# A fused LoRA layer and expert MLP: GpSimd's chunk loads wait for free tiles only, down bias first, the sort in five pieces, the tail in space of its own

## The chip, the cores and the metric

The kernel runs on one core of one Trainium2 chip. The metric is the device time of one execution in microseconds, from the first to the last thing that the core does. A profiled execution gives a trace of every instruction and transfer; its times are what the rows below show.

## What is computed

The input `x` has 32 samples of 128 rows and 512 columns, and each sample has 8 condition values. Two layers follow each other, each with a residual sum. Cut to what matters:

```python
def _L0_cond_ref(x, w, W_base, b_base, As, Bs):
    out = jnp.einsum('btc,oc->bto', x, W_base) + b_base
    h = jnp.einsum('btc,erc->bter', x, As)
    lora = jnp.einsum('bter,eor,be->bto', h, Bs, w)
    return out + lora * SCALING                     # SCALING = 2

def _L1_cond_ref(x, opcode_onehot, W_up, b_up, W_gate, b_gate, W_down, b_down):
    expert = jnp.argmax(opcode_onehot, axis=-1)     # one of 8 experts per sample
    up = jnp.einsum('bsd,bhd->bsh', x, W_up[expert]) + b_up[expert][:, None, :]
    gate = jnp.einsum('bsd,bhd->bsh', x, W_gate[expert]) + b_gate[expert][:, None, :]
    hidden = jax.nn.silu(up) * gate                 # 1024 columns
    return jnp.einsum('bsh,bdh->bsd', hidden, W_down[expert]) + b_down[expert][:, None, :]

x = x + _L0_cond_ref(x, cond_8, ...)
x = x + _L1_cond_ref(x, cond_8, ...)
```

All is float32. The second layer uses the expert with the largest condition value of the sample; one expert's up, gate and down weights are 6 MB.

## The kernel before, in words

**Split operands.** Every float32 operand of a product is split into a high part (a copy in TensorE's rounded float32 format, made by ScalarE) and a low part (whole minus high, made by VectorE at the helper `subtract`, L721). A product is then three matmuls: high x high, high x low, low x high (`product`, L938 to L940).

**First stage, eight groups of four samples.** Group `g` has 72 matmuls of 128x128 by 128x512: 12 for the low-rank part (`low_part`), 48 for the base weights, 12 for the expansion of the low-rank part. Between the first 12 and the last 12 lies a chain over three engines: VectorE scales the low-rank product (`low`, L759), ScalarE makes `low_hi` (L442), VectorE `low_lo`. Then VectorE adds bias and `x` (L775) and transposes the rows in blocks (`turn`, L748). ScalarE stores the result in column layout (`x1_scratch`), SyncE stores the turned rows (`nat_scratch`, L242), which are the residual of the second layer. Group 0 is the head: its weights come in five pieces (`l0_piece`), alternating with the four column blocks of `x`, and 11 warm matmuls on zeros (`WARM`) run until they have landed.

**The sort.** VectorE orders the samples by expert, so that samples of one expert follow each other; such a row of samples is a run. The work is some 60 tiny instructions on one partition that depend on each other (`sort_samples`, `make_table`). It ends in a `table` in SBUF: the sample of each step, a word of flags per step, the expert and the first step of each run. With these inputs there are eight runs with 5, 4, 6, 6, 2, 2, 5 and 2 samples, which begin at steps 0, 5, 9, 15, 21, 23, 25 and 30. SyncE and GpSimd wait for the whole table (`table_ready`) before they load a weight or a bias.

**Weights.** An expert's weights are 12 chunks of 512 KB: 8 for up and gate (`UG`), 4 for down. They land in raw tiles (`raw`, six chunks, and `raw_late`, six) and are converted to `w_hi` (ScalarE, L536) and `w_lo` (VectorE, L721) when the old run has used its chunk for the last time. The chunks of the first run are loaded by SyncE during the first stage, two in each group, in a ring of four tiles, and are converted by `first_run_high` (L437) and `weight_low`.

**GpSimd's loop.** GpSimd loads for all other runs. In iteration `r` it loads the gate and up bias of run `r+1` and its 8 first chunks, then the 4 down chunks of run `r`, then the down bias of run `r`. A chunk load waits until the tile's last content is converted (`wait_converted`), and until the chunk two places before has landed (`wait_landed`), so two chunks at most are open.

**Second stage, 32 steps.** Step `s` has 48 matmuls for sample `s` (four quarters: up and gate of each half of the hidden columns) and 24 for the down product of sample `s-2`. ScalarE seeds the four PSUM banks with the biases (L488), takes silu (L518); VectorE multiplies up and gate (`gated`, L815) and turns the hidden tile (L822); SyncE stores it and loads it back in the layout in which it is the stationary operand. ScalarE splits it (`hidden_high`, L504), and VectorE seeds the down bank with residual plus down bias (`seed_down`, L803), makes the low part (`hidden_low`, L829) and, where a run begins, converts the run's down chunks. ScalarE copies the finished down product (`finish`, L524) and SyncE stores it. At the tail the split of hidden 30 writes the same tile as all before it (`hid_hi`), which the down product of 29 reads.

Engines work through their own instructions in order; between engines only semaphores order the work. The second stage's steps 4 to 29 are a hardware loop of two steps.

Of the kernel before, what the change touches and what calls it, by code (L numbers as in the profile page):

```python
# [50 lines left out]
WARM = 11  # L51
# [12 lines left out]
T_LEN = T_START + E  # L64
# [3 lines left out]
def program(nc, x_t, cond_row, cond_t, l0_w, l0_b, l1_w, l1_b, out):  # L68
# [5 lines left out]
    with ExitStack() as ctx:  # L74
# [31 lines left out]
        one = place("one", 8)  # L106
        x1_0 = place("x1_0", D)
# [27 lines left out]
        wide = [place(f"wide{n}", B * E, offset=raw_at + 4 * n * B * E, parts=1) for n in range(2)]  # L135
# [17 lines left out]
        hid_hi, hid_lo = over(xs_at + 4 * 4 * D, "hid_split", [H, H], F32R)  # L153

# [7 lines left out]
        l0_loaded = [sem(f"l0_loaded{n}") for n in range(KD + 1)]  # L162
# [30 lines left out]
        def l0_piece(n):  # L193

            return slice(n * L0C, min((n + 1) * L0C, L0W))
# [22 lines left out]
        def _(sp):  # L218
            sp.dma_start(l0_raw[:, l0_piece(0)], l0_w[:, l0_piece(0)]).then_inc(l0_loaded[0], 16)
            for k in range(KD):  # L220

                sp.dma_start(xk(xg[0], k), xk(x_t[0], k)).then_inc(x_first[k], 16)
                sp.dma_start(l0_raw[:, l0_piece(k + 1)], l0_w[:, l0_piece(k + 1)]).then_inc(l0_loaded[k + 1], 16)
# [69 lines left out]
            def step(s, n, start=None, ahead_ends=False):  # L293
# [4 lines left out]
                if not ahead_ends:  # L298
# [13 lines left out]
            sp.wait_ge(base_done, G * KD)  # L312
            sp.wait_ge(nat_stored, 16 * NQ * G)
# [19 lines left out]
        def _(pool):  # L333
# [22 lines left out]
            def wait_landed(c, run):  # L356

                pool.wait_ge(raw_loaded[c], run * 16)

            pool.wait_ge(table_ready, 1)  # L360
            pool.wait_ge(turn_done, 3 * GS)
            first = entry(pool, T_EXPERT, 0, E - 1)
            load_bias(first, 0)
            load_bias_down(first, 0)
            runs = entry(pool, T_RUNS, 0, E)
            with pool.If(runs > 1):
# [14 lines left out]
                for c in range(EARLY, UG):  # L381
                    wait_converted(c, 0)
                    wait_landed(c - 2, 1)
                    load_chunk(expert, c)
                wait_landed(UG - 2, 1)
# [687 lines left out]
```

## Time and profile before

| | |
|---|---|
| timed runs | 690.28, 690.52, 690.83 us; median 690.52 |
| profiled execution | 691.89 us, span 690.1 us, mean granted TensorE clock 0.987 |
| TensorE busy | 666.6 us, 2,891 matmuls (11 of them warm) |
| VectorE, ScalarE, GpSimd busy | 366.9, 300.4 and 54.0 us |
| moved | 146.49 MB, mean 212 GB/s |
| chunk transfers | 512 KB each, median 4.7 us (`raw`) and 5.3 us (`raw_late`) from issue to landing |
| transfers of one sample | `x1` 256 KB in, residual 256 KB in, hidden 512 KB out and 4 x 128 KB in, result 256 KB out |

How to read it: the span is the time from the first to the last instruction of the trace. A timeline row is a start, a duration (both us), the engine, the line of the kernel, the operation with what it writes and reads, how many, and in square brackets how long the engine sat idle before it and who released it. The record of a pipelined matmul is longer than the distance to the next one; the distance between starts is the rate.

### The profile page before, as it was taken

The page shows a single profiled execution, that of the slowest core. Times are in us where ns is not written, and L with a number is a line of the kernel's source. Part 1 is how long each engine was busy: PE and PEld are TensorE (multiplying, and loading weights), DVE is VectorE, ACT ScalarE, POOL GpSimd, SP SyncE. Part 2 cuts the span into 40 slices and gives each one's busy share as a digit, 9 for nine tenths or more (in the row PEclk, how much of TensorE's full clock was granted, in tenths as well). Part 3 has the DMA queues.
Part 4 walks back from the last instruction along what each step waited for, and adds up shares of the span by engine and source line. Part 5 has one row for each costly group of instructions (what it writes and reads, how often), then busy time and mean ns, then how long its engine had stood idle before and what let it go on. Part 6 is the DMA issues. An engine that isn't in the chain of part 4 may idle for free.

```text
span 690.1 us, 11250 instructions
## 1 busy us (share of the span) xinstructions
PE 666.6 (97%) x2891; PEld 545.9 (79%) x2891; DVE 366.9 (53%) x500; ACT 300.4 (44%) x432; POOL 54.0 (8%) x109
## 2 busy tenths in 40 slices
PE   8999999999999999999999999999999979699978
PEld 5777878878888888888888888888888768588866
DVE  5868586643337364636335544337477471535632
ACT  5114143323346356435336444346476542436422
POOL 0000000001002100110001110001111211100000
PEclk9999999999999999999999999999999999899997
DMA  8178888759767956893347873357889697663240
GB/s 275 62 220 262 289 293 267 220 151 302 257 206 254 268 178 214 253 302 128 106 160 227 246 254 119 119 173 250 250 293 299 232 322 248 205 205 107 98 146 31
DMA packets 78275, 146.49 MB, mean 212 GB/s; under 512 B 7089, under 2 KB 42930, under 8 KB 76338
## 3 DMA queue, kind: packets, MB, share of 16 engines
q1 hardware_dynamic: 59040, 82.86, 38.5%
q0 software_dynamic: 13888, 54.53, 24.2%
q10 hardware_dynamic: 5330, 8.93, 3.8%
q14 instruction: 14, 0.11, 0.1%
q8 instruction: 3, 0.05, 0.0%
HBM read 104.35 MB, written 41.94 MB: 212 GB/s over the span
## 4 chain that ended last, share of the span: by engine, by line
PE 66%; DMA 20%; DVE 5%; issue 4%; SPq 2%; POOLq 1%; ACT 1%; DVEq 0%; ACTq 0%; POOL 0%
PE bank L938 22%; PE bank L940 22%; PE bank L939 22%; DMA raw<-l_w 10%; DMA raw_late<-l_w 5%; DMA x_scratch<-xg 3%; DMA l_raw<-l_w 1%; DVE xg L775 1%; DMA nat_scratch<-turned 1%; SPq L242 1%; DMA bias<-l_b 1%; DVE turned L748 1%; DVE w_lo L721 1%; DVE x_lo L721 0%; POOLq L214 0%
## 5 line engine op out<-in xcount | busy, mean ns | idle before, releaser
L488 ACT ACTIVATE bank<-bias 128x512 f32 (+1 forms) x128 | 76.6, 599 | 112.8 <-DVE hidden L815 82.4
L938 PE MATMUL bank<-w_hi,hid_split 128*128 128x512 f32 x248 | 99.5, 401 | 13.8 <-DVE w_lo L721 13.8
L940 PE MATMUL bank<-w_hi,x_split_odd 128*128 128x512 f32 x264 | 102.7, 389 | 0.0
L938 PE MATMUL bank<-w_hi,x_split_even 128*128 128x512 f32 x264 | 102.7, 389 | 0.0
L939 PE MATMUL bank<-w_lo,x_split_even 128*128 128x512 f32 x264 | 102.7, 389 | 0.0
L938 PE MATMUL bank<-w_hi,x_split_odd 128*128 128x512 f32 x256 | 99.7, 389 | 1.2 <-DVE x_split_odd L721 1.2
L815 DVE TENSOR_TENSOR hidden<-bank,early 128x512 f32<-128x512 f32 x64 | 44.2, 690 | 105.0 <-PE bank L940 105.0
L939 PE MATMUL bank<-w_lo,x_split_odd 128*128 128x512 f32 x256 | 99.6, 389 | 0.0
L940 PE MATMUL bank<-w_hi,x_split_even 128*128 128x512 f32 x256 | 99.6, 389 | 0.0
L939 PE MATMUL bank<-w_lo,hid_split 128*128 128x512 f32 x248 | 99.0, 399 | 0.0
L940 PE MATMUL bank<-w_hi,hid_split 128*128 128x512 f32 x248 | 98.8, 399 | 0.0
L721 DVE TENSOR_TENSOR w_lo<-raw,w_hi 128x1024 fp32r<-128x1024 f32 x54 | 63.6, 1210 | 36.4 <-ACT w_hi L536 21.0
L504 ACT ACTIVATE hid_split<-late 128x1024 fp32r<-128x1024 f32 x31 | 32.9, 1062 | 108.3 <-PE bank L940 102.1
L938 PEld LDWEIGHTS bank<-w_hi,hid_split 128*128 128x128 f32 x248 | 48.2, 194 | 25.2 <-DVE w_lo L721 10.7
L803 DVE TENSOR_TENSOR bank<-row,bias 128x512 f32<-128x512 f32 x32 | 22.4, 699 | 79.9 <-DMA bias<-l_b 32.5
L938 PE MATMUL bank<-x_hi,l_hi 128*128 128x512 f32 x160 | 62.3, 390 | 0.8 <-DVE x_lo L721 0.8
L940 PE MATMUL bank<-x_hi,l_lo 128*128 128x512 f32 x160 | 62.3, 389 | 0.0
L939 PE MATMUL bank<-x_lo,l_hi 128*128 128x512 f32 x160 | 62.2, 389 | 0.0
L518 ACT ACTIVATE early<-bank 128x512 f32<-128x512 f32 x64 | 37.9, 592 | 52.1 <-PE bank L940 52.1
L829 DVE TENSOR_TENSOR hid_split<-late,hid_split 128x1024 fp32r<-128x1024 f32 x31 | 37.9, 1222 | 40.4 <-ACT hid_split L504 40.4
L939 PEld LDWEIGHTS bank<-w_lo,x_split_even 128*128 128x128 f32 x264 | 49.5, 188 | 10.4
L940 PEld LDWEIGHTS bank<-w_hi,x_split_odd 128*128 128x128 f32 x264 | 49.5, 188 | 10.3
(101 smaller groups left out, 869.4 us busy)
## 6 DMA issues: line engine op xcount, KB each, us to landing
raw<-l_w POOLq DMA_DIRECT2D x42, 512.0 KB, 4.7
raw_late<-l_w POOLq DMA_DIRECT2D x42, 512.0 KB, 5.3
late<-hid_scratch SPq DMA_DIRECT2D x124, 128.0 KB, 3.2
nat_scratch<-turned SPq DMA_DIRECT2D x32, 256.0 KB, 4.7
bias<-l_b POOLq DMA_DIRECT2D x8, 1024.0 KB, 5.9
row<-nat_scratch SPq DMA_DIRECT2D x32, 256.0 KB, 3.1
hid_scratch<-late SPq DMA_DIRECT2D x16, 512.0 KB, 3.6
hid_scratch<-late_odd SPq DMA_DIRECT2D x16, 512.0 KB, 2.7
```

The lines of the kernel that those rows point to most:

```text
L242: sp.dma_start(nat_dram[bass.ds(g * GS, GS), :, :, i].rearrange("s j b n -> b (s j) n"), turned[i * QUAD:(i + 1) * QUAD, :].rearrange("b ( ...
L488: nc.scalar.activation(q_ps[q][:, :], bias[:, bass.ds((run % 2) * BIAS + q * N, N)], ACT.Copy).then_inc(q_seeded, 1)
L504: nc.scalar.activation(hid_hi[:, :].rearrange("p (k i a) -> p i k a", k=KH, i=NQ), hid_t[:, :].rearrange("p (i k a) -> p i k a", k=KH, i=N ...
L518: nc.scalar.activation(act_up[:, :], q_ps[2 * half][:, :], ACT.Silu).then_inc(silu_ready, 1)
L721: return nc.vector.tensor_tensor(lo, whole, hi.bitcast(F32), ALU.subtract)
L748: nc.vector.transpose(turned[:, sample].rearrange("p (j k a) -> p k j a", j=NQ, k=KD), xg[n][:, sample].rearrange("p (k j b) -> p k j b", ...
L803: nc.vector.tensor_tensor(d_ps[n][:, :].rearrange("t (k i a) -> t k i a", k=KD, i=NQ), resid[:, :].rearrange("t (i k a) -> t k i a", k=KD, ...
L815: nc.vector.tensor_tensor(hidden[:, :], q_ps[2 * half + 1][:, :], act_up[:, :], ALU.mult).then_inc(h_ready, 1)
L829: nc.vector.tensor_tensor(hid_lo[:, :].rearrange(by_quad, k=KH, i=NQ), hid_t[:, :].rearrange("p (i k a) -> p i k a", k=KH, i=NQ), hid_hi[: ...
L938: nc.tensor.matmul(dst, still_hi, moving_hi, start=first and not onto, stop=False, skip_group_check=onto)
L939: nc.tensor.matmul(dst, still_hi, moving_lo, start=False, stop=False, skip_group_check=onto)
L940: return nc.tensor.matmul(dst, still_lo, moving_hi, start=False, stop=last, skip_group_check=onto)
```

## The change

The parts, as they stand in the code:

1. GpSimd: `wait_landed` is gone from all chunk loads. In the loop the down bias of run `r` is issued at the head of the iteration, behind a wait on `h_ready`. The wait for the turned rows (`nat_stored`) stands only ahead of the fifth chunk of run 1, whose tile they share.
2. The sort: `sort_samples` and `make_table` become five pieces, `first_expert` behind group 0's turn and four more behind the turns of groups 1 to 4. The expert of the first run has a table entry of its own (`T_FIRST`) and is announced first (`table_ready` 1), the rest later (`table_ready` 2).
3. SyncE: no wait for the table ahead of the first store; the turned rows of the last group are stored behind the load of sample 2. VectorE no longer waits for that store ahead of turning hidden 0.
4. The head: 10 warm matmuls; the first weight piece is the 128 columns of the low-rank part alone; the first block of `x` is loaded by ScalarE's queue; the first three matmuls each wait for their own operands.
5. The tail: the splits of hidden 30 and 31 have tiles of their own (`tail_hi`, `tail_lo`) over the raw chunks.

```diff
-WARM = 11
+WARM = 10
+T_FIRST = T_START + E
...
-            return slice(n * L0C, min((n + 1) * L0C, L0W))
+            if n < 2:
+                return slice(0, ER) if n == 0 else slice(ER, L0C)
+            return slice((n - 1) * L0C, min(n * L0C, L0W))
...
-            sp.wait_ge(table_ready, 1)
-            first = entry(sp, T_EXPERT, 0, E - 1)
-            for g in range(G):
+            for g in range(G - 1):
                 store_turned(g)
                 if g + XB < G:
                     load_x(g + XB, g % XB, g // XB + 1)
+                if g == 0:
+                    sp.wait_ge(table_ready, 1)
+                    first = entry(sp, T_FIRST, 0, E - 1)
...
             sp.wait_ge(base_done, G * KD)
+            sp.wait_ge(table_ready, 2)
+            sp.wait_ge(x1_loaded[1], 16)
+            sp.wait_ge(x1_lo_ready, 1)
+            load_x1(2, 0)
+            store_turned(G - 1)
             sp.wait_ge(nat_stored, 16 * NQ * G)
...
                 pool.wait_ge(x1_loaded[1], 16)
-                pool.wait_ge(nat_stored, 16 * NQ * G)
                 pool.wait_ge(x1_stored[2], 16 * 2)
                 pool.wait_ge(bias_loaded, 16)
                 for c in range(EARLY):
+                    if c == FIRST_RING:
+                        pool.wait_ge(nat_stored, 16 * NQ * G)
                     wait_converted(c, 0)
-                    if c >= 2:
-                        wait_landed(c - 2, 1)
                     load_chunk(expert, c)
...
                     start = pool.value_load(table[0:1, bass.ds(r + T_START, 1)], min_val=1, max_val=B)
+                    start_before = pool.value_load(table[0:1, bass.ds(r + (T_START - 1), 1)], min_val=0, max_val=B)
+                    expert = entry(pool, T_EXPERT, r, E - 1)
+                    pool.wait_ge(h_ready, start_before * 2 + 3)
+                    pool.wait_ge(bias_down_loaded, r * 16)
+                    load_bias_down(expert, (r % 2) * BIAS)
...
                         for c in range(UG):
                             wait_converted(c, start)
-                            if c >= 2:
-                                wait_landed(c - 2, r + 1)
                             load_chunk(expert, c)
-                        wait_landed(UG - 2, r + 1)
-                        wait_landed(UG - 1, r + 1)
                     expert = entry(pool, T_EXPERT, r, E - 1)
-                    start_before = pool.value_load(table[0:1, bass.ds(r + (T_START - 1), 1)], min_val=0, max_val=B)
                     for c in range(UG, CHUNKS):
                         wait_converted(c, start_before)
-                        if c >= UG + 2:
-                            wait_landed(c - 2, r)
                         load_chunk(expert, c)
-                    pool.wait_ge(bias_down_loaded, r * 16)
-                    load_bias_down(expert, (r % 2) * BIAS)
...
+            act.dma_start(xk(xg[0], 0), xk(x_t[0], 0)).then_inc(x_first[0], 16)
             act.wait_ge(one_ready, 1)
...
-            def last_hidden_high():
-
-                act.wait_ge(hid_loaded, B * 16 * NQ)
+            def tail_hidden_high(s, n, turned_rows):
+
+                act.wait_ge(hid_loaded, s * 16 * NQ + 16 * NQ)
+                act.wait_ge(early_ready, B * EARLY)
...
-            hidden_high(B - 2)
+            tail_hidden_high(B - 2, 0, hid_t)
             finish(B - 3, 1)
...
-            group(0, 0, first=True)
+            group(0, 0, first=True, sorting=first_expert)
             for g in range(1, G - 1):
-                group(g, g % XB, weights=(2 * g - 2, 2 * g - 1))
+                group(g, g % XB, weights=(2 * g - 2, 2 * g - 1),
+                      sorting={1: sort_samples, 2: find_runs, 3: make_words, 4: make_run_table}.get(g))
...
                 if start == 0:
 
                     dve.wait_ge(x1_stored[1], 16 * 4)
-                    dve.wait_ge(nat_stored, 16 * NQ * G)
...
+                def first_low_part():
+                    into = low_ps[:, :].rearrange("p (s t) -> p s t", s=GS)
+                    pe.wait_ge(l0_hi_ready, 1)
+                    pe.wait_ge(x_hi_ready, 1)
+                    nc.tensor.matmul(into, l0_hi[:, 0:ER], xk(x_hi, 0), start=True, stop=False)
```

GpSimd at the end of its loop's iteration, before: the last two down chunks of run `r` with what each waits for, and the down bias behind them.

```order
L339 ISA [waits raw_loaded8]
L339 DMA raw_late<-l_w 128x1024
L354 REGISTER_ALU
L339 ISA [waits raw_loaded9,down_ready]
L339 DMA raw_late<-l_w 128x1024
L349 ISA [waits bias_down_loaded]
L349 ISA
L349 DMA bias<-l_b 128x512
```

And at the head of the iteration, now: the down bias of run `r`, and then the wait ahead of the biases and chunks of run `r+1`.

```order
L402 REGISTER_ALU [waits h_ready]
L365 ISA [waits bias_down_loaded]
L365 ISA
L365 DMA bias<-l_b 128x512
L404 REGISTER_ALU
L404 COMPARE_AND_BRANCH
L220 ISA
L220 TENSOR_LOAD table
L220 ISA x2
L406 REGISTER_ALU
L407 REGISTER_ALU [waits q_seeded]
```

The down bias (128x512) moved from the last place of the iteration to the first; no load names a landing (`raw_loaded`) any more.

VectorE ahead of the first `low` (L759), before: the end of the sort, then the chain of group 0.

```order
L673 MAX sort_rows<-sort_rows 1x8 [waits table_step]
L674 MATCH_REPLACE sort_rows<-sort_rows 1x32 [waits table_step]
L759 TENSOR_TENSOR low<-bank,lora_w 128x512 [waits low_done,table_step]
L721 TENSOR_TENSOR low_lo<-low,low_hi 128x512 [waits low_hi_ready]
L721 TENSOR_TENSOR x_lo<-xg_62,x_hi 128x4x128 [waits x_hi_ready] x4
```

The same place now, where `low` is at L776.

```order
L740 TENSOR_TENSOR l_lo<-l_raw,l_hi 128x512 [waits l0_hi_ready]
L808 TENSOR_SCALAR lora_w<-lora_w 128x32 [waits lora_w_loaded]
L776 TENSOR_TENSOR low<-bank,lora_w 128x512 [waits low_done,base_b_loaded,lora_w_loaded]
L740 TENSOR_TENSOR low_lo<-low,low_hi 128x512 [waits low_hi_ready]
L740 TENSOR_TENSOR x_lo<-xg_62,x_hi 128x4x128 [waits x_hi_ready] x4
```

`low` follows the head's splits directly; the sort's instructions stand behind the turns of groups 0 to 4.

## Rows read from the trace of the kernel before

**Rows 1.** Section 1 of the page, TensorE: busy us, share of the span, instructions.
```profile
PE 666.6 (97%) x2891; PEld 545.9 (79%) x2891; DVE 366.9 (53%) x500; ACT 300.4 (44%) x432; POOL 54.0 (8%) x109
```

**Rows 2.** Waits, TensorE: waiter, released by: us in total, times, longest us.
```profile
PE bank L938 <- DVE w_lo L721: 13.8, 3, 5.8
PE bank L938 <- DVE low_lo L721: 2.8, 4, 1.2
...
PE bank L938 <- DVE x_split_odd L721: 1.2, 1, 1.2
```

**Rows 3.** Timeline of TensorE around stop A.
```profile
550.87 0.39 PE L939 MATMUL bank<-w_lo,x_split_odd 128*128 128x512 f32 x1
551.10 0.39 PE L940 MATMUL bank<-w_hi,x_split_odd 128*128 128x512 f32 x1
555.52 0.53 PE L938 MATMUL bank<-w_hi,hid_split 128*128 128x512 f32 x1 [4.04 <-DVE w_lo L721]
...
559.51 0.39 PE L939 MATMUL bank<-w_lo,hid_split 128*128 128x512 f32 x1
```

**Rows 4.** Windows: length; busy us of PE, PEld, DVE, ACT, POOL; clock, DMA share, GB/s.
```profile
60.00:140.00 80.00, 79.32 (x350) 65.37 (x349) 53.08 (x75) 24.93 (x35) 1.21 (x2) 1.00 0.82 265
480.00:560.00 80.00, 75.96 (x329) 62.41 (x328) 52.31 (x58) 46.97 (x64) 13.71 (x27) 0.98 0.86 275
556.00:558.00 2.00, 2.00 (x7) 1.52 (x6) 2.00 (x3) 0.00 (x0) 0.43 (x1) 0.50 0.98 346
560.00:565.00 5.00, 5.00 (x24) 4.14 (x23) 2.59 (x5) 3.43 (x6) 0.86 (x2) 1.00 1.03 371
```

**Rows 5.** Timeline of TensorE, stop B.
```profile
589.65 0.39 PE L940 MATMUL bank<-w_hi,x_split_odd 128*128 128x512 f32 x1
...
600.27 0.40 PE L939 MATMUL bank<-w_lo,hid_split 128*128 128x512 f32 x1
```

**Rows 6.** Timeline of TensorE, the tail.
```profile
668.55 0.39 PE L940 MATMUL bank<-w_hi,hid_split 128*128 128x512 f32 x1
...
678.91 0.39 PE L940 MATMUL bank<-w_hi,hid_split 128*128 128x512 f32 x1
```

**Rows 7.** Timeline of TensorE, the first real matmul.
```profile
7.17 0.47 PE L938 MATMUL bank<-x_hi,l_hi 128*128 128x512 f32 x1 [0.78 <-DVE x_lo L721]
```

**Rows 8.** Timeline of VectorE, the seeds of the down product at stops A and B.
```profile
552.51 0.70 DVE L803 TENSOR_TENSOR bank<-row,bias 128x512 f32<-128x512 f32 x1 [5.84 <-DMA bias<-l_b]
...
592.83 0.70 DVE L803 TENSOR_TENSOR bank<-row,bias 128x512 f32<-128x512 f32 x1 [17.47 <-DMA bias<-l_b]
```

**Rows 9.** Timeline of GpSimd, iteration of stop B: first down chunks, then the down bias.
```profile
580.44 1.19 POOL L339 DMA_DIRECT2D raw_late<-l_w  x2 [6.50 <-issue]
...
588.10 0.54 POOL L349 DMA_DIRECT2D bias<-l_b  x1 [0.25 <-issue]
```

**Rows 10.** Timeline of ScalarE, the fourth down chunk at stops A and B.
```profile
551.71 1.06 ACT L536 ACTIVATE w_hi<-raw_late 128x1024 fp32r<-128x1024 f32 x1 [1.63 <-DMA raw_late<-l_w]
...
592.02 1.06 ACT L536 ACTIVATE w_hi<-raw_late 128x1024 fp32r<-128x1024 f32 x1 [1.69 <-DMA raw_late<-l_w]
```

**Rows 11.** Timeline of ScalarE and VectorE at the tail.
```profile
669.04 1.06 ACT L504 ACTIVATE hid_split<-late 128x1024 fp32r<-128x1024 f32 x1 [7.62 <-PE bank L940]
670.00 0.58 ACT L524 ACTIVATE row<-bank 128x512 f32<-128x512 f32 x1
671.55 4.63 DVE L721 TENSOR_TENSOR w_lo<-raw_late,w_hi 128x1024 fp32r<-128x1024 f32 x4 [0.20 <-ACT w_hi L536]
```

**Rows 12.** Windows of VectorE: length, busy us, clock, DMA share, GB/s.
```profile
26.50:35.00 8.50, 7.21 (x38) 1.00 0.33 123
```

**Rows 13.** Timeline of VectorE, the first low.
```profile
19.36 0.69 DVE L759 TENSOR_TENSOR low<-bank,lora_w 128x512 f32<-128x512 f32 x1
```

**Rows 14.** Hidden scratch by tile, whole run; then 495 to 560 us.
```profile
DMA to landing us min/median/max: 2.5/3.2/9.4
DMA to landing us min/median/max: 2.8/4.9/7.1
```

More of the change, by code:

```diff
@@ L63 @@
 T_START = T_RUNS + 1
-T_LEN = T_START + E
+T_FIRST = T_START + E
+T_LEN = T_FIRST + 1
 WORD_MAX = 256 * E - 1
@@ L106, in program @@
         one = place("one", 8)
+        x1_0_at = at[0]
         x1_0 = place("x1_0", D)
@@ L133, in program @@
         warm = place("warm", N, BF16, offset=w_lo_at)
-        wide = [place(f"wide{n}", B * E, offset=raw_at + 4 * n * B * E, parts=1) for n in range(2)]
+        wide = [place(f"wide{n}", B * E, offset=x1_0_at + 4 * n * B * E, parts=1) for n in range(2)]
         cond = place("cond", B * E, offset=hidden_at, parts=1)
@@ L297, in step @@
                     load_hidden(s - 1, 1 - n, hid_t, start != 1)
-                if not ahead_ends:
+                if not ahead_ends and start != 0:
                     sp.wait_ge(x1_lo_ready, s + 1)
@@ L662, in sort_samples @@
                 then(nc.vector.tensor_copy(first8, spare[:, 0:1]))
+                then(nc.vector.tensor_scalar(key[:, 0:1], first8, -1.0, float(E), ALU.mult, ALU.add))
+                then(nc.vector.tensor_copy(sort_rows_i[0:1, 2 * B:2 * B + 1], key[:, 0:1]))
+                nc.vector.tensor_single_scalar(table[0:1, T_FIRST:T_FIRST + 1], sort_rows_i[0:1, 2 * B:2 * B + 1], E - 1, ALU.bitwise_and)\
+                  .then_inc(table_ready, 1)
+            def sort_samples():
                 then(nc.vector.tensor_tensor(spare, spare, first8.to_broadcast([1, B]), ALU.subtract))
@@ L674, in sort_samples, with find_runs @@
                     then(nc.vector.match_replace(left[(n + 1) % 2], top, left[n % 2], -1e9))
-            def make_table():
+            keys_i, behind_i = sort_rows_i[0:1, 2 * B:3 * B], sort_rows_i[0:1, 3 * B:4 * B]
+            behind, changed, run, shifted, after = ordered, key, other, spare, cond[0:1, 0:B]
+            def find_runs():
+                dve.wait_ge(table_ready, 1)
                 then(nc.vector.tensor_scalar(spare, ordered, -1.0, None, ALU.mult))
-                keys_i, behind_i = sort_rows_i[0:1, 2 * B:3 * B], sort_rows_i[0:1, 3 * B:4 * B]
                 then(nc.vector.tensor_copy(keys_i, spare))
@@ L683, in make_table @@
                 then(nc.vector.tensor_single_scalar(behind_i, keys_i, 5, ALU.arith_shift_right))
-                behind, changed, run, shifted, after = ordered, key, other, spare, cond[0:1, 0:B]
                 then(nc.vector.tensor_copy(behind, behind_i))
@@ L749, in turn, with group @@
                                         xg[n][:, sample].rearrange("p (k j b) -> p k j b", k=KD, j=NQ)).then_inc(turn_done, 1)
-            def group(g, n, weights=None, first=False, last=False):
-                if first:
-                    sort_samples()
+            def group(g, n, weights=None, first=False, last=False, sorting=None):
                 dve.wait_ge(low_done, g + 1)
@@ L777, in group @@
                       .then_inc(x1_made, 1)
-                if first:
-                    make_table()
                 turn(g, n)
+                if sorting is not None:
+                    sorting()
                 if weights is not None:
@@ L948, in low_part @@
                         got.then_inc(low_done, 1)
+                def first_low_part():
[3 more added lines that the diff above has]
+                    nc.tensor.matmul(into, l0_hi[:, 0:ER], xk(x_hi, 0), start=True, stop=False)
+                    pe.wait_ge(l0_lo_ready, 1)
+                    nc.tensor.matmul(into, l0_lo[:, 0:ER], xk(x_hi, 0), start=False, stop=False)
+                    pe.wait_ge(x_lo_ready, 1)
+                    nc.tensor.matmul(into, l0_hi[:, 0:ER], xk(x_lo, 0), start=False, stop=False)
                 if not first:
@@ L956, in group @@
                 for k in range(KD):
-                    if first:
-                        pe.wait_ge(l0_lo_ready, k + 1)
+                    if first and k > 0:
                         pe.wait_ge(x_lo_ready, k + 1)
+                        pe.wait_ge(l0_lo_ready, k + 2)
                         low_part(k)
+                    elif first:
+                        first_low_part()
+                        pe.wait_ge(l0_lo_ready, 2)
                     for m in range(KD):
```

66 lines of the change are left out of this document (35 added, 31 removed).

## The prediction, made before the changed kernel ran

> **What bounds the kernel now.** I read the page first: TensorE is busy for 666.6 of 690.1 us [rows 1]. The 2,880 real matmuls (32 samples x 72, and 8 groups x 72) follow each other at 0.227 us, as two neighbours show [rows 3], so they need 653 us at full rate, and the change touches none of them. All that it can win is the other 37 us of the span. The waits of TensorE say where these are: three stops behind `w_lo`, 13.8 us together, four behind `low_lo`, 2.8 us, one behind `x_split_odd`, 1.2 us [rows 2]. Then I read the starts of the matmuls around each stop. A record is 0.39 us long at a pitch of 0.227, so a stop costs 0.16 us more than its wait row says, and the matmul after it takes about 0.1 us longer. By starts, with 0.227 taken off per step:
>
> - Stop A: from 551.10 to 559.51 there are 11 steps, 8.41 - 2.50 = **5.9 us**. 4.2 us of it is standing still [rows 3]; the rest is the matmuls after it, issued every 0.43 us, where the granted clock was 0.50, the 1.2 GHz level [rows 4].
> - Stop B: 589.65 to 600.27, 11 steps: 10.62 - 2.50 = **8.1 us** [rows 5].
> - Tail: 668.55 to 678.91, 15 steps: 10.36 - 3.41 = **6.95 us** [rows 6]. The three waits sum to 13.8, A and B have 4.0 and 5.8 of it, so TensorE stood for 4.0 + 0.16 here and lost 2.8 to the low clock.
> - The four `low_lo` stops, at 21, 38, 56 and 89 us: 2.8 + 4 x 0.26 = **3.9 us**. The `x_split_odd` stop at 153: 1.2 + 0.26 = **1.5 us** [rows 2].
> - Head: the first real matmul starts at 7.17 us [rows 7]. What then remains, 37 - 26.3 - 7.2 = 3.5 us, lies behind the last matmul and stays.
>
> **Stops A and B: down bias first.** VectorE seeds the down product of a sample by adding residual and down bias, and behind that it converts the run's down chunks. Before both stops it sat at exactly this add, for 5.84 and 17.47 us, until the bias landed [rows 8]. The bias was the last thing that GpSimd issued in its iteration, at 588.10 for B, behind four down chunks that began at 580.44 [rows 9], and those stood behind eight chunks of a run that is needed much later. The change puts the bias at the head of the iteration, behind a wait on `h_ready`. For B that is passed when sample 24 is through its first half. Counting back from 551.33 by the pitch, step 25 starts at 540.4, step 24 at 524.1, its first half ends near 530; for A it is two steps earlier, near 497. What is late next? The down chunks. ScalarE finished the fourth at 552.8 and 593.1 [rows 10]; VectorE needs 1.2 us behind it (4.63 for four [rows 11]), which makes 554.0 and 594.3. TensorE, had it not stopped at 551.33 and 589.88, would reach the fourth chunk 18 matmuls later, at 555.4 and 594.0. So even with chunks no earlier both stops shrink to 0.3 us or less. And they come earlier: without the landing waits the four go out as soon as their tiles are free and GpSimd is past the eight, some 20 to 30 us before 540 and 580. I take the whole 5.9 + 8.1 = **14.0 us**; bounds 8 (some standing and some low clock stay) and 14.0.
>
> Behind the new `h_ready` wait stand the next run's bias and its eight chunks. They wait for `q_seeded` anyway, which with runs of two samples or more comes later, so the new wait costs 0.
>
> **Sort in pieces, table in two steps.** Before, 24 small VectorE instructions lie ahead of the first `low`, and 38 behind the first group, from 26.5 to 35 us [rows 12]. `low` of group 0 could start at 18.05 (48 matmuls after 7.17) and started at 19.36 [rows 13]: the stop at 21. The second block delays `low` of group 1: the stop at 38. SyncE waits for the table ahead of its first store and first chunk, so the chunk stream starts at 42 us and not near 30. The stops at 56 and 89 inherit that, since late chunks are converted ahead of the next `low`. After: nothing ahead of the first `low`; 11 instructions behind turn 0; then 12, 18, 8 and 12 in groups 1 to 4. At 8.5 / 38 = 0.22 us each the largest piece takes 4.0 us. A group lasts 72 x 0.227 = 16.3 us and VectorE was busy for 53.08 of 80 us in this stretch, 10.8 per group [rows 4], so 1.5 us of slack remain in the worst group. I take all four stops as gone, **3.9 us**; bounds 0 and 3.9.
>
> **Start of step 1.** VectorE held the split of sample 1 behind its first turn, which waited for the store of the turned rows: the stop behind `x_split_odd` [rows 2]. That wait goes, and the last turned store goes out behind the sample loads and no longer shares the engines with them. **1.5 us**; bounds 0 and 1.5. The price: residual 0 and the store of hidden 0 queue on SyncE behind that store, some 5 us. Hidden 0 is needed two steps after it was made (22 us), which leaves about 3 us.
>
> **Head.** One warm matmul less, a first weight piece of 64 KB, and the first x block on ScalarE's queue. The ten warm matmuls end their issue at about 5.8 us, the floor, 1.4 under 7.17. But the base columns must land and be split before the fourth matmul, and they are still the second transfer on SyncE. Bounds 0 and 1.4; I take **0.9**, nearer the floor.
>
> **Tail.** Before, ScalarE split hidden 30 (669.04) and copied result 29 (670.00) ahead of the down chunks, both behind TensorE's last use; VectorE's first part came at 671.55 [rows 11]. After, the split has space of its own and runs earlier, but the copy still stands ahead of the chunks. So one ScalarE pitch goes, 670.00 - 669.04 = **1.0 us**, and the standing falls from 4.15 to about 3.2 us. After 4.2 us of standing the clock was low, after the 1.4 of the stop at 153 it was not; 3.2 is nearer the former, so I keep the 2.8 us. Bounds 0 and 3.8.
>
> **Sum.** 14.0 + 3.9 + 1.5 + 0.9 + 1.0 = 21.3 us. The profiled execution took 691.89 us, 1.8 around its span of 690.1; it becomes 670.6, with a span of 668.8. The median of the timed runs is 690.52, 1.4 under the profiled one, so **669.2 us** is the forecast of the median.
>
> **Rivals.**
> - *The clock holds in the tail*: 669.2 - 2.8 = 666.4. For it: 3.2 us of standing lies between a case with and one without a fall. Chance 0.2.
> - *The first stage gives nothing*: the pieces make `low` late again, or the chunk stream stays bound by transfers (DMA share 0.82 over 60 to 140 [rows 4]). The 3.9 and half of the head are missing: 673.5. Against it: the stream starts 12 us earlier. Chance 0.12.
> - *Transfers take a part back*: without landing waits up to twelve chunks and a bias, 7.3 MB, are queued at a run change. A sample moves 1.75 MB of its own per 16.3 us, 107 GB/s. Over 36 us both want 310 GB/s; from 480 to 560 the engines gave 275 at a share of 0.86 [rows 4]. A stop of 2 to 4 us at one or two of the dense run changes gives 671 to 677. Chance 0.15.
> - *Slower*, one mechanism: per-sample transfers of SyncE's queue wait behind queued chunks at every run change. Hidden transfers landed in 4.9 us in the busy stretch, 3.2 over the run [rows 14]. The split of a hidden tile takes 2.3 us from a step's start and is used 10.9 us in; with the result copy and the seed between them about 7 us are free. It decides from 21.3 / 7 = 3.0 us of stop per run change, so landings have to be 10 us late seven times; at 3.5 us each the time is 669.2 + 24.5 = 693.7. Against it: at 560 to 565 us all queues together moved 371 GB/s, with SyncE's among them [rows 4]. Chance 0.05.
> - *GpSimd does not get ahead*, because its issues block with more than the three open transfers that the trace shows: the bias is first all the same, and the time is the forecast's. No case of its own.
>
> The Trainium skill bears on the slower rival in "DMA: Bandwidth & Descriptors", section "Queues, rings and completion order": an engine takes turns between queues packet by packet, but a completion increment lands only after every earlier write of that DMA engine, across its queues. By the first half nothing is lost; by the second the completions of SyncE's transfers are dragged along by chunk writes, which is that rival's mechanism. The 4.9 against 3.2 us agree with a mild form of it.
>
> **Numbers.** Forecast (667.5 to 671) 0.44, tail clock 0.2, first stage 0.12, partial 0.15, slower 0.05, better than all of these 0.04. The range 665.3 to 676.5 takes in the tail clock, the bounds of the head, the missing first stage and most of the partial case. A measurement of this kernel can tell about 0.2% (1.4 us) from no change: faster 0.94, within it 0.02, slower 0.04.
>
> **What would show it.** TensorE waits behind `w_lo` once, for some 3 us, and no more near 545 and 580 us; VectorE's add waits for no bias; the four waits behind `low_lo` and the one behind `x_split_odd` are gone; the first matmul on x starts near 5.8 us; GpSimd issues without gaps for landings. It is wrong if new stops stand behind hidden or sample splits or seeded banks at run changes, or if the `low_lo` stops stay.

## The result and the profile after

| | before | changed |
|---|---|---|
| timed runs, same chip | 690.4 us (689.06 to 690.83, 4 runs) | 682.94 us (682.51 to 683.09, 4 runs) |
| span of the profiled execution | 690.1 us | 681.4 us |
| lost by TensorE between its matmuls | 25.7 us | 17.9 us |

The ratio is 0.9875, with a 95% interval from 0.9848 to 0.9902: faster by 1.2%. The forecast was 669.2 us, with a range up to 676.5, so the time lies 13.7 us above it and outside the range. The last row of the table is the sum, over all neighbours among the 2,880 real matmuls, of the time between two starts less 0.227 us.

Section 1 of the changed kernel's page, its row of granted clock, and its rows of chunk loads (number, size, median us from issue to landing):

```profile
PE 662.7 (97%) x2890; PEld 544.7 (80%) x2890; DVE 366.5 (54%) x504; ACT 299.3 (44%) x433; POOL 54.0 (8%) x109
...
PEclk9999999999699999999999999999999999999998
...
raw<-l_w POOLq DMA_DIRECT2D x42, 512.0 KB, 5.6
raw_late<-l_w POOLq DMA_DIRECT2D x42, 512.0 KB, 9.2
```

Busy time tells almost nothing here (662.7 beside the 666.6 of [rows 1]). The clock row does: one slice is low, the eleventh of 40, at 170 to 187 us, far from stops A and B. And a chunk now takes 5.6 and 9.2 us from issue to landing, where it took 4.7 and 5.3. The waits of TensorE and the second row of VectorE's, changed kernel:

```profile
PE bank L954 <- DVE hid_split L848: 9.3, 2, 9.1
PE bank L954 <- DVE w_lo L740: 3.5, 1, 3.5
...
DVE bank L822 <- DMA row<-nat_scratch: 82.1, 15, 10.3
```

Against [rows 2] everything that was to go is gone: `low_lo` and `x_split_odd` have no row, and `w_lo` stands once, in the tail. In their place is one wait of 9.1 us for the split of a hidden tile. The starts of TensorE's matmuls show where:

```profile
170.07 0.39 PE L956 MATMUL bank<-w_hi,x_split_even 128*128 128x512 f32 x1
179.56 0.79 PE L954 MATMUL bank<-w_hi,hid_split 128*128 128x512 f32 x1 [9.10 <-DVE hid_split L848]
180.15 0.63 PE L955 MATMUL bank<-w_lo,hid_split 128*128 128x512 f32 x1
180.58 0.63 PE L956 MATMUL bank<-w_hi,hid_split 128*128 128x512 f32 x1
```

This is the first down product, of sample 0, in step 2. TensorE stands for 179.56 - 170.07 = 9.49 us, and the matmuls after it start every 0.43 us until 185.6. Summed by starts, the stop costs 12.2 us. The windows (length; busy us of PE, PEld, DVE, ACT, POOL; clock, DMA share, GB/s) show what the chip did meanwhile:

```profile
165.00:170.00 5.00, 5.00 (x24) 4.14 (x23) 0.00 (x0) 0.00 (x0) 0.54 (x1) 1.00 1.01 415
170.00:175.00 5.00, 0.46 (x3) 0.04 (x1) 0.00 (x0) 0.00 (x0) 0.00 (x0) 1.00 1.06 319
175.00:180.00 5.00, 0.44 (x1) 0.44 (x2) 1.88 (x3) 2.69 (x4) 0.00 (x0) 0.53 0.45 146
```

Between 165 and 175 us VectorE and ScalarE do nothing at all, while the 16 DMA engines are full at 319 to 415 GB/s; from 170 us TensorE stands too. They wait for transfers. The chain of waits names them (start, us, what):

```profile
146.52 0.43 SPq L252
...
148.72 10.10 DMA nat_scratch<-turned
...
159.97 6.94 DMA hid_scratch<-late
...
168.24 8.73 DMA late<-hid_scratch
177.00 1.06 ACT hid_split L512
178.08 1.24 DVE hid_split L848
179.32 0.24 issue
179.56 0.79 PE bank L954
```

One megabyte of turned rows, then the store of hidden 0, then its load, one behind the other on SyncE. GpSimd's chunk loads of run 1 stand beside them. Its timeline, changed kernel:

```profile
145.85 2.32 POOL L355 DMA_DIRECT2D raw<-l_w  x4 [82.21 <-DMA early<-x_scratch]
159.45 0.53 POOL L355 DMA_DIRECT2D raw<-l_w  x1 [11.29 <-DMA nat_scratch<-turned]
160.06 0.53 POOL L361 DMA_DIRECT2D bias<-l_b  x1
160.72 0.53 POOL L355 DMA_DIRECT2D raw<-l_w  x1
161.31 1.12 POOL L355 DMA_DIRECT2D raw_late<-l_w  x2
```

There are two bursts: four chunks while the turned rows are stored, and four more with a bias (2 MB in 3 us of issue) exactly when hidden 0 goes out. In the kernel before, the same eight chunks went out one or two at a time from 152.74 to 177.69 us; hidden 0 was stored from 155.39 and split by ScalarE at 168.59, and VectorE was done with it at 170.92, 5.0 us before TensorE came for it at 175.97. Those rows of before, SyncE, ScalarE and VectorE:

```profile
155.39 0.33 SPq L282 DMA_DIRECT2D hid_scratch<-late  x1
163.50 1.84 SPq L291 DMA_DIRECT2D late<-hid_scratch  x4
...
168.59 1.06 ACT L504 ACTIVATE hid_split<-late 128x1024 fp32r<-128x1024 f32 x1 [1.89 <-DMA late<-hid_scratch]
...
169.69 1.23 DVE L829 TENSOR_TENSOR hid_split<-late,hid_split 128x1024 fp32r<-128x1024 f32 x1 [1.89 <-ACT hid_split L504]
```

Two changes meet in this place: the later turned store on SyncE, and the chunk loads of GpSimd, which have lost their landing waits and, for the first four, the wait for the turned rows. The experiments take them apart.

### The profile page after: what moved, and what is told of

The parts are those of the page before. It is cut to its first block, busy times and chain, and to the rows that moved or that the text cites. A ratio compares the mean times of both kernels' runs of the same rounds, so it can differ in the third digit from the quotient of the medians.

```text
span 681.4 us, 11224 instructions
## 1 busy us (share of the span) xinstructions
PE 662.7 (97%) x2890; PEld 544.7 (80%) x2890; DVE 366.5 (54%) x504; ACT 299.3 (44%) x433; POOL 54.0 (8%) x109
## 4 chain that ended last, share of the span: by engine, by line
PE 91%; DMA 5%; DVE 1%; SPq 1%; ACT 1%; issue 0%; ACTq 0%
PE bank L954 31%; PE bank L955 30%; PE bank L956 30%; DMA nat_scratch<-turned 1%; DMA late<-hid_scratch 1%; DMA hid_scratch<-late 1%; DMA xg<-x_t 1%; DMA x_scratch<-xg 0%; DVE xg L792 0%; DMA early<-x_scratch 0%; SPq L252 0%; DVE w_lo L740 0%; DVE hid_split L848 0%; SPq L302 0%; ACT w_hi L545 0%
## 5 line engine op out<-in xcount | busy, mean ns | idle before, releaser
L954 PE MATMUL bank<-w_hi,hid_split 128*128 128x512 f32 x240 | 94.8, 395 | 9.3 <-DVE hid_split L848 9.3
L954 PE MATMUL bank<-w_hi,x_split_even 128*128 128x512 f32 x256 | 99.6, 389 | 0.0
L955 PE MATMUL bank<-w_lo,x_split_even 128*128 128x512 f32 x256 | 99.6, 389 | 0.0
L954 PE MATMUL bank<-w_hi,x_split_odd 128*128 128x512 f32 x256 | 99.6, 389 | 0.0
L956 PE MATMUL bank<-w_hi,x_split_odd 128*128 128x512 f32 x256 | 99.6, 389 | 0.0
L956 PE MATMUL bank<-w_hi,x_split_even 128*128 128x512 f32 x256 | 99.6, 389 | 0.0
L955 PE MATMUL bank<-w_lo,hid_split 128*128 128x512 f32 x240 | 94.5, 394 | 0.0
L956 PE MATMUL bank<-w_hi,hid_split 128*128 128x512 f32 x240 | 94.3, 393 | 0.0
L822 DVE TENSOR_TENSOR bank<-row,bias 128x512 f32<-128x512 f32 x32 | 22.4, 699 | 94.3 <-DMA row<-nat_scratch 82.1
L954 PEld LDWEIGHTS bank<-w_hi,hid_split 128*128 128x128 f32 x240 | 45.7, 190 | 19.7 <-issue 10.2
L956 PEld LDWEIGHTS bank<-w_hi,x_split_even 128*128 128x128 f32 x256 | 48.0, 188 | 10.0
L956 PEld LDWEIGHTS bank<-w_hi,x_split_odd 128*128 128x128 f32 x256 | 48.0, 188 | 10.0
L955 PEld LDWEIGHTS bank<-w_lo,x_split_odd 128*128 128x128 f32 x256 | 48.0, 188 | 10.0
```

What stands on the lines that cost most here:

```text
L822: nc.vector.tensor_tensor(d_ps[n][:, :].rearrange("t (k i a) -> t k i a", k=KD, i=NQ), resid[:, :].rearrange("t (i k a) -> t k i a", k=KD, ...
L954: nc.tensor.matmul(dst, still_hi, moving_hi, start=first and not onto, stop=False, skip_group_check=onto)
L955: nc.tensor.matmul(dst, still_hi, moving_lo, start=False, stop=False, skip_group_check=onto)
L956: return nc.tensor.matmul(dst, still_lo, moving_hi, start=False, stop=last, skip_group_check=onto)
```

## The experiments

Each ratio is against the kernel before on the same chip (692.29, 692.91 and 693.29 us in the three series). What is quoted was written before the run.

### The down bias first, and nothing else

The kernel before, with the bias at the head of GpSimd's iteration; the landing waits stay.

```diff
+                    pool.wait_ge(h_ready, start_before * 2 + 3)
+                    pool.wait_ge(bias_down_loaded, r * 16)
+                    load_bias_down(expert, (r % 2) * BIAS)
...
-                    pool.wait_ge(bias_down_loaded, r * 16)
-                    load_bias_down(expert, (r % 2) * BIAS)
```

> The kernel before with one edit: the down bias of run r at the head of GpSimd's iteration; landing waits stay. If the bias alone made stops A and B: both gone, 690.5 - 14.0 = 676.5 us, the other stops as before. If late down chunks made them just as much: VectorE then waits on the fourth down chunk, at least half of the 14 us stays, 683 us or more.

Measured: 685.16 us, ratio 0.9912 [0.9876, 0.9948], as the second expectation has it. Stop A is gone, stop B is not. TensorE, ScalarE and VectorE of this kernel at B:

```profile
586.91 0.50 PE L940 MATMUL bank<-w_hi,hid_split 128*128 128x512 f32 x1 [2.87 <-DVE w_lo L723]
...
584.54 1.06 ACT L538 ACTIVATE w_hi<-raw_late 128x1024 fp32r<-128x1024 f32 x1 [9.80 <-DMA raw_late<-l_w]
...
591.72 1.06 ACT L538 ACTIVATE w_hi<-raw_late 128x1024 fp32r<-128x1024 f32 x1 [1.59 <-PE bank L942]
...
585.63 1.23 DVE L723 TENSOR_TENSOR w_lo<-raw_late,w_hi 128x1024 fp32r<-128x1024 f32 x1 [10.11 <-ACT w_hi L538]
```

By starts B costs 7.9 us here, where it was 8.1. VectorE no longer waits for a bias but for ScalarE, and ScalarE for the chunks, 9.80 us for the first down chunk. That one is converted at 584.54, beside 584.84 in the kernel before, and the fourth at 591.72, beside 592.02 in [rows 10]: the chunk stream kept its absolute time, while TensorE, with A's loss gone, came to its first down chunk at 583.65 and not at 589.65 [rows 5].

### No landing waits, and the bias still last

The kernel before without `wait_landed` in GpSimd's loop; run 1's chunks keep it.

```diff
-                            if c >= 2:
-                                wait_landed(c - 2, r + 1)
                             load_chunk(expert, c)
-                        wait_landed(UG - 2, r + 1)
-                        wait_landed(UG - 1, r + 1)
...
-                        if c >= UG + 2:
-                            wait_landed(c - 2, r)
```

> The kernel before without the landing waits inside GpSimd's loop (they stay for run 1); the down bias is still the last transfer of the iteration. If the place of the bias is the cause of stops A and B: it still queues behind twelve chunks and a bias, and at least half of the 14 us stays, 683 us or more. If the landing waits were the cause (everything of the iteration, the bias too, was issued late because of them): the bias is issued near 525 and 558 us and lands in time, both stops are gone or under 1 us, 676.5 us.

Measured: 677.33 us, ratio 0.9784 [0.9751, 0.9817]. TensorE's waits in this kernel:

```profile
PE bank L932 <- DVE w_lo L715: 4.0, 1, 4.0
PE bank L932 <- DVE low_lo L715: 3.6, 4, 1.2
```

The one `w_lo` row left is the tail; A and B are both gone, though the bias is still behind the chunks. It now goes out at 521.96 and 554.60 us, with the chunks ahead of it. So the landing waits were the cause of B, and the bias was only the last in the queue that they delayed; for A either edit is enough by itself. This part alone, with no other edit, gains more than the whole change does (ratio 0.9784 beside 0.9875).

### The sort in pieces, and nothing else

The kernel before with the five pieces and the early first expert, as in part 2 of the change's diff.

> The kernel before with the sort in five pieces and the early first expert, nothing else. By the prediction's step the four stops behind low_lo go, 3.9 us, 686.6 us. By its rival (the pieces make later low chains late) stops behind low_lo stay in groups 2 to 4, 689 us or more.

Measured: 685.44 us, ratio 0.989 [0.9852, 0.9928]. All four `low_lo` waits are gone; `x_split_odd` stays, and so does `w_lo`, three times (stops A and B and the tail) for 13.2 us. The gain is larger than the 3.9 us expected, 7.5 us by the medians and 5.9 by the spans (690.1 and 684.2). By starts stop A costs 4.2 us here, with a small one behind it counted in, and the tail 5.7, where they were 5.9 and 6.9; B costs 9.2 and not 8.1. No run shows why A, B and the tail shifted.

### The landing waits back in the changed kernel

```diff
                     wait_converted(c, 0)
+                    if c >= 2:
+                        wait_landed(c - 2, 1)
                     load_chunk(expert, c)
```

and likewise at all other chunk loads.

> The changed kernel with all landing waits back, nothing else. Contention theory (GpSimd's chunk bursts hold up the store and the load of hidden 0): the stop at 170 us (about 12 us with its low clock) shrinks to under 2 us, 671 to 673 us. Order theory (the last turned store now stands ahead of hidden 0 on SyncE's queue, and that alone costs the time): the stop stays at 8 us or more, 680 us or more. Both expect no stop at 545 and 580 us.

Measured: 685.28 us, ratio 0.9903 [0.9868, 0.9937]. Stop B is back, which neither theory had expected (2.91 us at 585.84, 1.29 at 594.58 and 1.82 at 597.14, the clock low after the first; 7.4 us by starts), and the stop behind hidden 0 is shorter but there: 6.48 us from 169.47, 8.4 by starts where it was 12.2. With two open chunks at most, the new order on SyncE, with chunks still beside the turned store, is thus enough for most of the stop. TensorE in this kernel:

```profile
175.95 0.79 PE L969 MATMUL bank<-w_hi,hid_split 128*128 128x512 f32 x1 [6.09 <-DVE hid_split L863]
```

### The turned store back in its old place

```diff
-            for g in range(G - 1):
+            for g in range(G):
                 store_turned(g)
...
-            store_turned(G - 1)
```

> The changed kernel with SyncE's store of the last group's turned rows back in its old place, ahead of the loads of the second stage. Order theory: the stop at 170 us is gone, 670.7 us plus 0 to 1.5 us for a later sample 1. Contention theory: the bursts of GpSimd still meet the store and load of hidden 0, and a stop of 5 us or more stays, 676 us or more.

Measured: 674.71 us, ratio 0.9772 [0.973, 0.9815]. Hidden 0 goes out at 149.82 us, 10.2 us earlier than in the changed kernel, and the stop shrinks to 3.52 us (169.69 to 173.21), 3.4 by starts. Neither theory had this: the old order takes away most of the stop, and the bursts alone keep the rest. From store to split hidden 0 now takes 20.8 us. TensorE in this kernel:

```profile
173.21 0.49 PE L953 MATMUL bank<-w_hi,hid_split 128*128 128x512 f32 x1 [3.13 <-DVE hid_split L847]
```

### Run 1's chunks behind hidden 0

The changed kernel; GpSimd waits for the load of hidden 0 before it sends any chunk of run 1.

```diff
                 pool.wait_ge(x1_stored[2], 16 * 2)
+                pool.wait_ge(hid_loaded, 16 * NQ)
```

> The changed kernel, but GpSimd starts on the chunks of run 1 only when hidden 0 has been loaded back; SyncE's order stays as changed. Contention theory: store of turned rows lands near 155 us, hidden 0 near 164 us, no stop at 170 us, 670.7 us. Order theory: store and two transfers in a row are too long even without chunks beside them, a stop of 5 us or more stays, 676 us or more.

Measured: 671.21 us, ratio 0.972 [0.9675, 0.9764], span 668.3 us. The stop is gone, with the new order on SyncE kept. SyncE and ScalarE of this kernel:

```profile
154.60 0.43 SPq L293 DMA_DIRECT2D hid_scratch<-late  x1
158.42 1.75 SPq L302 DMA_DIRECT2D late<-hid_scratch  x4
...
162.66 1.06 ACT L513 ACTIVATE hid_split<-late 128x1024 fp32r<-128x1024 f32 x1 [2.16 <-DMA late<-hid_scratch]
```

Store and load take 3.8 and 4.2 us, 8.1 together, beside 17.0 in the changed kernel. The span that the prediction gave, 668.8 us, is within 0.5 us of this kernel's: nearly all that the forecast missed is this one place. The wait moves the chunks beside hidden 1, though, whose down product starts 0.04 us late at 186.12: nothing is to spare there.

### Hidden 0's store ahead of the turned store

```diff
             load_x1(2, 0)
+            store_turned_hidden(0, 0)
             store_turned(G - 1)
```

(and left out in step 0). The bursts stay.

> The changed kernel with one more move on SyncE: the store of hidden 0 goes ahead of the last turned store; GpSimd's burst stays. If the length of SyncE's row of transfers ahead of hidden 0 is what counts: the stop at 170 us is under 2 us, 671 to 673 us. If the burst beside the transfers is enough by itself: hidden 0 is still late by 3 us or more, as it was with the old order, 674 us or more.

Measured: 679.3 us, ratio 0.9816 [0.9784, 0.9848]. Hidden 0 is issued at 149.89 us, and still the stop is 7.19 us long: SyncE's next instruction after the turned rows is the residual, which waits until they have landed at 160.89, so the load of hidden 0 starts at 161.31, in the middle of the second burst, and is there only at 174.38.

### Which burst it is

Two kernels, each with one burst moved. In the first, the second burst waits for hidden 0:

```diff
                         pool.wait_ge(nat_stored, 16 * NQ * G)
+                        pool.wait_ge(hid_loaded, 16 * NQ)
```

> The changed kernel, with one wait added: where run 1's chunk loads begin, GpSimd sends the first four and then waits for hidden 0's load (instead of for the last turned store) before it sends the rest with the down bias. So the first burst (four chunks issued at 145.9 us) stays beside the last turned store, and the second (159.5 to 162.4 us) no longer runs beside hidden 0's store and load. Theory one, that the second burst is what lengthens hidden 0's round trip: store about 3 us and load about 4 us instead of 6.9 and 8.7, ScalarE's split some 6 to 8 us earlier, TensorE's stop behind hidden 0's split at most 2 us and its clock stays up; span about 671, time about 673. Theory two, that the first burst does the harm through the turned store (landed 13 us after its first issue): the stop stays over 5 us, the clock falls, span 677 or more.

Measured: 672.59 us, ratio 0.9695 [0.963, 0.9761]. SyncE and ScalarE:

```profile
159.42 0.43 SPq L293 DMA_DIRECT2D hid_scratch<-late  x1
163.20 1.75 SPq L302 DMA_DIRECT2D late<-hid_scratch  x4
...
167.35 1.06 ACT L513 ACTIVATE hid_split<-late 128x1024 fp32r<-128x1024 f32 x1 [6.74 <-DMA late<-hid_scratch]
```

Hidden 0 goes out as late as in the changed kernel (159.42 beside 159.97), and is in time: 7.9 us from store to split, and one start 0.04 us late at 169.66. The burst, now at 168 to 171 us, meets hidden 1 instead, whose split comes at 183.15 and stops TensorE for 2.13 us at 186.14. The other kernel lets the first burst wait for the turned store, so all eight chunks go out together:

```diff
                 pool.wait_ge(x1_stored[2], 16 * 2)
+                pool.wait_ge(nat_stored, 16 * NQ * G)
                 pool.wait_ge(bias_loaded, 16)
                 for c in range(EARLY):
-                    if c == FIRST_RING:
-                        pool.wait_ge(nat_stored, 16 * NQ * G)
```

> The changed kernel, with GpSimd's wait for the last turned store moved from ahead of run 1's fifth chunk to ahead of its first. So nothing of GpSimd runs beside the turned store, and all eight chunks with the down bias go out when that store has landed, beside hidden 0's store. Theory one (second burst decides): the turned store lands some 5 us earlier, near 154.5 us, but the burst of eight then meets hidden 0's store and load, and the stop stays at 5 us or more; span 677 or more. Theory two (first burst decides): the earlier landing of the turned store is the gain, the split comes 5 us or more earlier, the stop is at most 3 us and the clock stays up; span about 672. If both carry a part, the stops of this run and of the one with the second burst held back each lie between 1 and 6 us, and the two gains add up to about the 14 us by which the split moves when all chunks wait.

Measured: 679.1 us, ratio 0.9812 [0.975, 0.9874]. SyncE and ScalarE:

```profile
153.99 0.43 SPq L293 DMA_DIRECT2D hid_scratch<-late  x1
160.20 1.74 SPq L302 DMA_DIRECT2D late<-hid_scratch  x4
...
174.26 1.06 ACT L511 ACTIVATE hid_split<-late 128x1024 fp32r<-128x1024 f32 x1 [13.38 <-DMA late<-hid_scratch]
```

The turned store is free of chunks and hidden 0 goes out 6.0 us earlier, but its round trip beside eight chunks takes 20.3 us, and the stop is 6.91 us. So of the two bursts it is the one beside hidden 0's own store and load that makes the stop. All these kernels in one table, us, as SyncE's, ScalarE's and TensorE's timelines show them:

| kernel | hidden 0 issued | split starts | round trip | TensorE stops |
|---|---|---|---|---|
| before | 155.39 | 168.59 | 13.2 | no |
| changed | 159.97 | 177.00 | 17.0 | 9.49 |
| landing waits back | 158.45 | 173.38 | 14.9 | 6.48 |
| turned store back | 149.82 | 170.64 | 20.8 | 3.52 |
| hidden store first | 149.89 | 174.38 | 24.5 | 7.19 |
| first burst late | 153.99 | 174.26 | 20.3 | 6.91 |
| second burst late | 159.42 | 167.35 | 7.9 | 0.27 |
| all chunks behind hidden 0 | 154.60 | 162.66 | 8.1 | no |

(A matmul that did not stop starts 0.23 us after its neighbour. With the hidden store first, part of the round trip is SyncE's wait for the turned rows.)

The table and the losses by starts say how the two causes share the stop. Old order and two open chunks (before): no stop. Old order with bursts: 3.4 us. New order with two open chunks: 8.4. Both: 12.2. With no chunk at all beside hidden 0 the round trip is 8 us, shorter than the 13.2 of the kernel before, and this makes up for the late issue, with nothing left over (0.04 us late when the second burst waits).

### The tail: the copy behind the chunks

The kernel with all chunks behind hidden 0, and ScalarE's copy of result 29 moved behind the down chunks of the last run:

```diff
-            finish(B - 3, 1)
...
             last_down(B - 2)
+            finish(B - 3, 1)
```

> As e4 (the changed kernel with GpSimd's chunks of run 1 behind hidden 0), and at the tail ScalarE converts the last run's down chunks ahead of the copy of result 29. If the copy alone holds the tail: the stop behind w_lo (3.6 us and about 1.9 us at the low clock) is gone, 5.5 us under e4. If the use of the last down chunk by sample 29 or the hidden split holds it: at least 2 us of standing stay and the gain is under 2 us.

Measured: 667.48 us, ratio 0.964 [0.9608, 0.9672], span 665.7 us, mean granted clock 1.000. This is the fastest of all versions. Its span is 2.6 us under that of the kernel that it starts from, and not 5.5 as expected: the tail's loss by starts fell from 5.2 to 1.0 us, but hidden 1 stopped TensorE for 0.9 us at 186 us, and the first real matmul started 0.3 us later. TensorE's waits in it:

```profile
PE bank L955 <- DVE hid_tail L857: 0.9, 1, 0.9
PE bank L955 <- DVE hid_split L849: 0.6, 1, 0.6
```

The tail stop behind `w_lo` is gone, the clock does not fall before the last matmul, and of the 25.7 us between matmuls 2.3 are left.

## Why the prediction was wrong, by its steps

**The step that failed is the price under "Start of step 1".** It said that the residual and the store of hidden 0 queue behind the turned store for "some 5 us", and that this "leaves about 3 us" of slack. Two numbers in it were wrong. The issue of hidden 0 moved from 149.82 us (turned store in its old place) to 159.97, by 10.2 us: the residual waits for the landing of the turned rows. Some 5 us is what the order costs with no chunk beside that store (154.60 us, all chunks behind hidden 0); the other 5.4 us came with the four chunks beside it, which the same change had set free. And the round trip was taken as fixed, but it went from 13.2 to 17.0 us beside the burst. Together 14.0 us, against 5.0 us of slack in the trace before: 9.0 us are missing, near the 9.3 us for which TensorE stood. That it came 5.7 us earlier than before took hardly anything from the slack, as hidden 0 was turned 5.2 us earlier too (149.47 beside 154.65 us). With the low clock the price was 12.2 us, not 0, which is nearly all of the 12.6 us between the span forecast (668.8) and measured (681.4). Beside it are 0.5 us of a small stop at 573.96 and about as much in the head, against a cheaper tail.

**The rivals.** The mechanism of the slower rival, SyncE's transfers held up by queued chunks, is what happened, but once and not at seven run changes. VectorE's add waits for a residual 15 times, 82.1 us in all, up to 10.3 each, where it was 7 times and 32.0 us in the trace before. At the run changes this lay inside the slack of two steps, but for the 0.5 us at 573.96. The rival called "transfers take a part back" had a stop of 2 to 4 us at the dense run changes; the one that came cost 12.2 us and lay ahead of the first run change, and its 671 to 677 did not reach the time. What I gave no case was one place where less slack is left because another part of the same change uses it up.

The rule of the Trainium skill quoted there ("DMA: Bandwidth & Descriptors", section "Queues, rings and completion order"), that a completion lands only after all earlier writes of that DMA engine across its queues, agrees with this: hidden 0's store took 3.8 us beside no chunk and 6.9 beside the burst. The runs do not tell this rule from a plain sharing of bandwidth, since the engines were also busy: a share of 0.91 at 282 GB/s from 160 to 167 us, during the store, and of 1.03 at 347 from 167 to 177, during the load.

**Stops A and B, 14.0 us: right in size, half wrong in its reason.** Both went. But the bias was not what B needed: alone it took away A and left 7.9 of B's 8.1 us. The sentence "even with chunks no earlier both stops shrink to 0.3 us or less" was wrong, as it took TensorE's arrival from the trace before, in which A's loss still stood ahead of B. The landing waits were the cause of B, and without them A goes too; the next sentence, on the chunks going out earlier, carried the gain by itself.

**Sort in pieces, 3.9 us: right** for the four waits, which are gone in the changed kernel and with this part alone; why this part alone gained 5.9 us of span is open. **`x_split_odd`, 1.5 us: right**, the wait is gone. **Head, 0.9 us:** the first real matmul starts at 6.37 us, 0.8 earlier than [rows 7], and 0.6 us is lost again in the steps behind it, the most of it where the base columns are late. The 0.8 is a figure of one run each: the first real matmul starts at 6.43 to 7.17 us in the four kernels with the old head and at 5.77 to 6.37 in the eight with the new one. **Tail, 1.0 us:** mis-sized. The standing fell from 4.15 to 3.6 us and not to 3.2, since ScalarE first copies result 29 and then waits 0.36 us; but the low clock took 1.6 us and not 2.8, so that the tail costs 5.2 us by starts and not 5.95. That the clock took less is no merit of the change: with the old tail and the same 4.15 us of standing the tail costs 6.9 us in the trace before, but 5.7 with the down bias first and with the sort in pieces; with the new one and 3.6 us it costs 3.7 to 6.3. ScalarE and TensorE of the changed kernel in the tail, for [rows 11] and [rows 6]:

```profile
661.94 0.60 ACT L533 ACTIVATE row<-bank 128x512 f32<-128x512 f32 x1 [6.61 <-PE bank L956]
662.90 3.90 ACT L545 ACTIVATE w_hi<-raw_late 128x1024 fp32r<-128x1024 f32 x4 [0.36 <-issue]
...
665.36 0.47 PE L954 MATMUL bank<-w_hi,hid_tail 128*128 128x512 f32 x1 [3.45 <-DVE w_lo L740]
```

## What to carry to other kernels

Where a throttle on background loads is taken away, look for the foreground round trip with the least slack, and hold back those few loads that would meet it; the rest of the throttle can go. One wait ahead of the first run's chunks took away a stop of 12.2 us here, while stops A and B, 14.0 us, stayed gone. The loads that are held back meet the next round trip instead: hidden 1 came 0 to 1.9 us late in the three kernels that did this. And when several stops are removed at once, each later one must be costed against an engine that arrives earlier by the sum of those before it, as the transfers behind it may keep their absolute times.

## What the runs showed of the hardware

- A 512 KB store and its load back, 3.8 and 4.2 us with no chunk beside them, took 6.2 and 14.1 us beside a burst of eight 512 KB loads. All queues together moved 396 GB/s from 160 to 167 us and 340 from 167 to 174 there, beside 172 GB/s in the quiet case (154 to 163): more bytes in all, and each of the waited-for ones later.
- SyncE's own issue of the four DMAs of the turned store took 3.10 to 3.36 us in the eight kernels with no chunk issued beside it, 4.32 with the landing waits, and with the first burst 4.85 (second burst late) and 5.98 (changed kernel). That one queue's traffic slows another's issue is how I read these; it is not shown apart from other causes.
- How long TensorE stood does not settle by itself whether the granted clock falls. It did not fall around a stop of 3.52 us at 170 us (turned store back), nor around the 3.84 us of the tail with the first burst late. Around the same 3.84 us of the tail it fell in six other kernels: in one some 1.3 us before TensorE began again, in the others 0.3 to 1.5 us after. By starts the tail costs 3.7 us without the fall and 5.2 to 6.3 with it. During the stops of 6.48 us and more at 170 us it fell every time; for 175 to 180 us in the changed kernel it was at 0.53, near the 1.2 GHz level.
